# Expert tiles with f32 up products on weights loaded per tile, slots blanked in pieces, routing on GpSimd

## The chip, the core and the metric

The kernel runs on one core of a Trainium2 chip. Its engines are TensorE (PE: matmuls and transposes; PEld its weight loads), VectorE (DVE), ScalarE (ACT), GpSimd (POOL) and SyncE (SP, which issues most DMAs); each works through its own list of instructions and waits on semaphores that others raise. The metric is the device time of one execution in microseconds. Smaller is better.

## What is computed

Two layers on x of shape (4, 512, 128). Layer 0 adds causal attention (16 heads of 8) and a mixture of 8 experts, of which each token uses 2; layer 1 adds attention in a window of 32 and a feed-forward block with FP4-quantised operands. Both halves of a layer read the same normalised x.

```python
def _L0_ffn_ref(x, w_up, w_down, b_up, b_down, w_router):
    logits = jnp.einsum('bsd,ed->bse', x, w_router)
    top_vals, top_idx = jax.lax.top_k(logits, TOP_K)
    router_weights = jax.nn.softmax(top_vals, axis=-1)
    up = jnp.einsum('eud,bsd->bseu', w_up, x) + b_up
    h = jax.nn.gelu(up, approximate=False)
    down = jnp.einsum('edu,bseu->bsed', w_down, h) + b_down
    sel = jnp.take_along_axis(down, top_idx[..., None], axis=2)
    return jnp.einsum('bskd,bsk->bsd', sel, router_weights)
...
x = x + _L0_attn_ref(xn, ...) + _L0_ffn_ref(xn, ...)
xn = _layernorm(x, axis=-1)
x = x + _L1_attn_ref(xn, ...) + _L1_ffn_ref(xn, ...)
```

Here B=4 batches, T=512 tokens, D=128, E=8 experts, U=512 hidden units (UT=4 blocks of 128).

## The kernel before

The order of the work is written out by hand, engine by engine, in five stretches of the profile:

- **Projections**, to 35 us: norms, q, k, v and the router's logits.
- **attend(0)**, 35 to 222 us: 16 chunks of (batch, heads) go through a pipeline of steps k = -2 to 17. In a step TensorE scores ten fills (L1530), VectorE reduces each to its row maxima (L1213), the maxima are turned into rows (m_rows) and loaded back by SP into a ring beside q (L461), a second pass scores with them (L1536), ScalarE exponentiates (L812) and TensorE multiplies with v_aug, which GpSimd makes (L638).
- **experts**, 228 to 446 us: the tokens' rows have been sorted into slots in DRAM, in tiles of 128 rows that belong to one expert. There are 46 tiles, two halves of 23 (HT). For a tile TensorE turns the rows (turn, L1661), multiplies with the expert's w_up (up, L1664 to L1674) and, after ScalarE's gelu (L793), with its w_down (down, L1683); VectorE scales the result (L1298) and GpSimd sends it as a scatter to sums (L611). Three points per tile hold work of other kinds: in the first half attention's output projection and the quantising of layer 1's weights, in the second half attention and feed-forward parts of layer 1's first batches (shares, with the start points A_FROM and F_FROM). up of tile j, then down of tile j-1.
- **attend(1)** and the rest of layer 1, to 645 us, then its output projection.

What the change touches:

- **Router.** largest_two() (L1124) finds a token's two experts on VectorE at step -1 of attend(0); rank_choices() (L1495) on TensorE at step 0 counts them; route() (L1147) and gate() (L1180) on VectorE at step 1 make each row's slot, each tile's expert (tile_i) and the gates. ScalarE's Exp for the shares is at step 0 (L824).
- **Slots.** One DMA blanks all slots (L511), in SP's list behind the stores of q and k and ahead of attend(0).
- **Rows.** GpSimd makes and sends a row tile at each of steps 2 to 9 and two at each of 14 to 17 (make_row L585, send_row L599): x normalised, split in three bf16 parts, and 8 words of data, 200 words in all, in two indirect DMAs.
- **w_up.** It is loaded whole at the start (2 MB) into the buffer of w_down; GpSimd splits it in three bf16 parts in eight cuts (split_up_weights, L571; steps -2 to 1 and 10 to 13); w_down follows at step 15 (L466).
- **The tile's rows** are loaded by SP four tiles ahead (expert_rows L476): x_in has four buffers, and a load waits until the tile four before is turned and its owners are set. expert_sums (L495) and store_rows of layer 1 stand between these loads at some tiles.
- **up** is 24 bf16 matmuls a tile, six products of parts for each of four blocks:

```python
for u in range(UT):
    w = w_parts[:, bass.ds(e * UT + u, 1)]
    o = ps[j % 2][:, u * P:(u + 1) * P]
    for i, (p, q) in enumerate(((0, 0), (0, 1), (0, 2), (1, 0), (1, 1), (2, 0))):
        ins = pe.matmul(o, w[:, :, p].rearrange("p a d -> p (a d)"), x_t[:, j % 2, q],
                        start=(i == 0), stop=(i == 5))
```

## Time and profile before

| | us |
|---|---|
| median of 3 runs | 661.12 (660.62 to 662.45) |
| the profiled execution | 657.29 |
| its span in the profile | 655.6 |

| engine | busy us | share of the span |
|---|---|---|
| TensorE | 521.2 | 79% |
| VectorE | 415.1 | 63% |
| ScalarE | 296.5 | 45% |
| GpSimd | 228.0 | 35% |

TensorE's granted clock is 0.88 of full speed over the span. The shares are means over stretches with different limits, so a table by stretch and the timeline of single places are read below. In a timeline row the number in brackets is the idle time of the engine before the instruction and what ended it; a count such as x24 puts equal instructions in a row together. A queue's own row (SPq) spans its issues and the waits between them.

### The profile page before, as it was taken

How to read it: one execution, taken by the hardware profiler on the slowest of the kernel's cores; microseconds unless marked ns; L12 is line 12 of the kernel's file. 1: busy time of each engine (PE TensorE's matmuls, PEld its weight loads, DVE VectorE, ACT ScalarE, POOL GpSimd, SP SyncE). 2: the span in 40 equal slices, each digit the busy share in tenths (PEclk: the TensorE clock that was granted, in tenths of full speed). 3: DMA queues.
4: the chain of work that ended last, by engine and by line, in shares of the span. 5: the costliest groups of instructions: out<-in, count | busy, mean ns of one | idle time of the engine just before them, and what ended most of it. 6: DMA issues, size and time to landing. Idle time of an engine off the chain costs nothing. (4 is left out here: it accounts for less than half of the span.)

```text
span 655.6 us, 16054 instructions
## 1 busy us (share of the span) xinstructions
PE 521.2 (79%) x4988; PEld 319.7 (49%) x4988; DVE 415.1 (63%) x1335; ACT 296.5 (45%) x647; POOL 228.0 (35%) x539
## 2 busy tenths in 40 slices
PE   4761838998889795989998966886879878887896
PEld 3610313343334374868887765774334335333545
DVE  8595788989895121273338698356386795658432
ACT  2601526777777431233333663360136644463443
POOL 5023333777657886122222312112113131212120
PEclk9955579999999878989997987995569879997999
DMA  6399102222110521011122412203101301311002
GB/s 234 117 315 321 43 1 59 76 69 73 57 44 22 192 77 47 22 52 40 50 82 60 146 38 83 87 9 82 33 26 51 123 26 49 125 39 39 26 4 64
DMA packets 48242, 50.85 MB, mean 78 GB/s; under 512 B 6093, under 2 KB 40730, under 8 KB 47920
## 3 DMA queue, kind: packets, MB, share of 16 engines
q1 hardware_dynamic: 45168, 44.61, 22.2%
q0 software_dynamic: 3008, 5.39, 2.4%
q8 instruction: 38, 0.62, 0.4%
q14 instruction: 28, 0.23, 0.1%
HBM read 25.85 MB, written 24.63 MB: 77 GB/s over the span
## 5 line engine op out<-in xcount | busy, mean ns | idle before, releaser
L812 ACT ACTIVATE arena<-bank 128x512 f32<-128x512 f32 (+2 forms) x256 | 138.5, 563 | 122.9 <-PE bank L1508 121.8
L1530 PE MATMUL bank<-k_ring,q_ring 48*128 48x160 bf16 (+4 forms) x512 | 105.4, 294 | 58.5 <-DMA q_ring<-m_rows 16.0
L1213 DVE CUSTOM_DVE_ANT_0 bank<-bank,causal 128x512 f32<-128x512 f32 (+3 forms) x256 | 119.1, 518 | 22.8 <-PE bank L1530 10.4
L1530 PEld LDWEIGHTS bank<-k_ring,q_ring 48*128 48x128 bf16 x512 | 33.9, 99 | 137.9 <-issue 58.1
L1536 PE MATMUL bank<-q_ring,k_ring 51*128 51x160 bf16 (+4 forms) x512 | 99.1, 280 | 1.7 <-DMA q_ring<-m_rows 1.1
L611 POOL DMA_INDIRECT sums<-arena,own_i x46 | 47.8, 1040 | 145.4 <-DVE arena L1298 119.5
L1220 DVE TENSOR_REDUCE mx<-bank 128x3 f32<-128x480 f32 (+1 forms) x96 | 55.4, 580 | 58.1 <-PE bank L1508 53.4
L793 ACT ACTIVATE arena<-bank,b_up 128x128 f32<-128x128 f32 x184 | 52.3, 368 | 86.4 <-PE bank L1672 86.3
L661 POOL TENSOR_TENSOR mxf<-zero,mx 128x16 f32<-128x16 f32 x32 | 7.1, 221 | 228.4 <-DVE mx L1220 139.9
L1573 PE MATMUL bank<-arena,v_aug 128*32 128x160 f32 (+4 forms) x1024 | 80.9, 394 | 2.2 <-issue 2.1
L1672 PE MATMUL bank<-arena,w_words 128*128 128x128 bf16 x1104 | 79.6, 229 | 0.7 <-DVE arena L1278 0.7
L1672 PEld LDWEIGHTS bank<-arena,w_words 128*128 x1104 | 70.2, 102 | 8.6 <-issue 2.4
L1298 DVE TENSOR_SCALAR arena<-bank,own_f 128x128 f32<-128x128 f32 x46 | 16.1, 351 | 67.6 <-PE bank L1683 65.6
L1683 PE MATMUL bank<-wdn,arena 128*128 x368 | 56.1, 300 | 3.1 <-DVE arena L1298 1.8
L1683 PEld LDWEIGHTS bank<-wdn,arena 128*128 128x128 f32 x368 | 50.1, 209 | 7.4 <-issue 3.7
L1508 PE MATMUL bank<-later,identb 64*128 64x256 bf16 (+1 forms) x320 | 47.5, 261 | 0.1
L1573 PEld LDWEIGHTS bank<-arena,v_aug 128*32 128x32 f32 x1024 | 21.7, 111 | 39.8 <-issue 35.9
L1508 PE MATMUL bank<-mask_q,identb 128*128 128x480 bf16 (+1 forms) x96 | 37.9, 395 | 0.0
L1536 PEld LDWEIGHTS bank<-q_ring,k_ring 51*128 51x128 bf16 x512 | 32.7, 97 | 10.3 <-ACT arena L812 4.7
L604 POOL DMA_INDIRECT slots<-rows,slot_i x32 | 33.0, 1032 | 10.0 <-POOL rows L597 5.1
L1213 DVE DVE_READ_ACCUMULATOR2_ANT mx<- 128x1 f32 x256 | 36.2, 142 | 0.0
L1508 PE MATMUL bank<-mask_k,identb 128*128 128x480 bf16 (+1 forms) x96 | 35.4, 369 | 0.0
(252 smaller groups left out, 841.3 us busy)
## 6 DMA issues: line engine op xcount, KB each, us to landing
q_ring<-q_rows SPq DMA_DIRECT2D x64, 96.0 KB, 2.3
k_ring<-k_rows SPq DMA_DIRECT2D x64, 96.0 KB, 2.4
slots<-blank SPq DMA_DIRECT2D x1, 4600.0 KB, 17.3
arena<-slots SPq DMA_DIRECT2D x46, 100.0 KB, 2.0
wdn<-in_w_up SPq DMA_DIRECT2D x1, 2048.0 KB, 9.6
wdn<-in_w_down SPq DMA_DIRECT2D x1, 2048.0 KB, 9.8
q_rows<-parts SPq DMA_DIRECT2D x5, 384.0 KB, 2.6
k_rows<-parts SPq DMA_DIRECT2D x5, 384.0 KB, 3.2
```

The costliest lines, as they stand in the source:

```text
L604: pool.indirect_dma_start(out=slots, out_offset=bass.IndirectOffsetOnAxis(ap=slot_i[:, w, t:t + 1], axis=0), in_=rows[:, t], in_offset=Non ...
L611: pool.indirect_dma_start(out=sums, out_offset=bass.IndirectOffsetOnAxis(ap=own_i[:, j % XB], axis=0), in_=y_out[:, j % YB], in_offset=Non ...
L793: act.activation(hid[:, j % 2, u], ps[j % 2][:, u * P:(u + 1) * P], ACT.Gelu, bias=b_up[:, bass.ds(e * UT + u, 1)]).then_inc(s("gelued"), 1)
L812: act.activation(prob(n, k, f, 0, w), banks[(k * nf + f) % len(banks)][:, 0:w], ACT.Exp, scale=SCALE).then_inc(s("exped", n), 1)
L1213: ins = dve.tensor_tensor_reduce(out=bank[:, at:at + w], in0=bank[:, at:at + w], in1=causal[:, T - w:T], scale=1.0, scalar=LOWEST, op0=ALU ...
L1220: ins = dve.tensor_reduce(dst, bank[:, at:at + count * w].rearrange("p (a w) -> p a w", w=w), AX_X, ALU.max)
L1508: return pe.matmul(pieces[:, first:first + (count - 1) * stride + 1:stride], identb[rows], m[rows].unsqueeze(1).to_broadcast([rows.stop - ...
L1530: ins1 = pe.matmul(bank1[:, at:at + w], q_ring[lo:lo + KR, r1, h % PAIR, P * t:P * (t + 1)], k_ring[lo:lo + KR, r1, h % PAIR, hi - w:hi], ...
L1536: ins2 = pe.matmul(bank2[:, at:at + w], k_ring[lo:lo + KM, r2, h % PAIR, P * t:P * (t + 1)], q_ring[lo:lo + KM, r2, h % PAIR, P * t:P * t ...
L1573: ins = pe.matmul(PO[32 * h:32 * h + 32, P * t:P * t + w], v_aug[:, k % 2, t, h], prob(n, k, f, at, w), start=(t == 0), stop=(t == TB - 1) ...
L1672: ins = pe.matmul(o, w[:, :, p].rearrange("p a d -> p (a d)"), x_t[:, j % 2, q], start=(i == 0), stop=(i == 5))
L1683: ins = pe.matmul(ps[2 + j % 2][:, 0:D], hid[:, j % 2, u], wdn[:, bass.ds(e * UT + u, 1)].rearrange("p a d -> p (a d)"), start=(u == 0), s ...
```

## The change

- **up.** x and w_up are no longer split. up is four f32 matmuls on wup[:, j % 4], 256 KB of the tile's expert. SP loads it for each tile: it reads tile_i into a register and issues a DMA at that offset, ahead of the tile's x_in load. The load waits for up of the tile four before, beside the waits that the rows had. The two loads of a tile raise one semaphore, so turn and owners wait for both.
- **Turn** is one f32 transpose instead of three bf16 ones, two tiles ahead of up (PREPARED) instead of one; x_t has three buffers.
- **Rows** have 136 words and are made by two GpSimd instructions instead of six. They go out one at each of steps 2 to 13, two at 14 and 15. The 32 split instructions and the 2 MB load at the start are gone.
- **Blank** is in eight pieces on SP: two at each of steps -1 and 0, one at each of 1 to 4, behind that step's m_rows load. w_down is in four pieces at steps 9 to 12.
- **Router.** largest_two() moves into the projections, ahead of the parts of batches 2 and 3; rank_choices() follows TensorE's projections; ranks_out() (4 VectorE instructions) stands ahead of attend(0); route() and gate() run on GpSimd at steps -2 and -1, with sums of eight as folds; choice_shares() (3 VectorE instructions) is after step -2, tile_owners() (6) at step 0, split_weights(1) stays at step 1. ScalarE's Exp is ahead of attend(0), behind its waits for the stores of q and k.
- SP's attend(0) is written out instead of a loop. A_FROM, F_FROM and LOADED_AT move by one to three points or by two tiles. TensorE's wait for the last y_ready moves from the end of experts to the first fill of attend(1). The second half of the sums is read into a buffer of its own (late_y).

```diff
-ROWS_AT_STEP = {**{k: (k - 2,) for k in range(2, 10)}, **{k: (2 * k - 20, 2 * k - 19) for k in range(14, 18)}}
+ROWS_AT_STEP = {**{k: (k - 2,) for k in range(2, 10)}, **{k: (k - 2,) for k in range(10, 14)},
+                **{k: (2 * k - 16, 2 * k - 15) for k in range(14, 16)}}
...
+CHUNKS_AT = {-1: (("slots0", 0), ("slots0", 1)), 0: (("slots0", 2), ("slots0", 3)),
+             1: (("slots1", 0),), 2: (("slots1", 1),), 3: (("slots1", 2),), 4: (("slots1", 3),),
+             **{9 + i: (("wdn", i),) for i in range(CHUNKS)}}
+PREPARED = 2
...
-        A_FROM = (12, 30, 83, 101)
-        F_FROM = (15, 42, 86, 119)
+        A_FROM = (15, 33, 84, 102)
+        F_FROM = (18, 45, 87, 120)
...
-                ("wrt", wrt[:], a["w_router"]), ("wup", wup, a["w_up"]),
+                ("wrt", wrt[:], a["w_router"]),
...
+                    if j >= XB:
+                        sp.wait_ge(s("up_mm"), j - XB + 1)
+                    e = sp.value_load(tile_i[0:1, j:j + 1], min_val=0, max_val=E - 1)
+                    sp.dma_start(wup[:, j % XB], a["w_up"][:, bass.ds(e * U, U)]
+                                 ).then_inc(s(f"x_loaded{j % XB}"), 16)
                     sp.dma_start(x_in[:, j % XB], slots[j * P:(j + 1) * P]).then_inc(s(f"x_loaded{j % XB}"), 16)
...
+                    if n == 0 and k == -2:
+                        route()
...
-                        if k in CUTS_AT:
-                            split_up_weights(CUTS_AT[k])
+                        if k == -1:
+                            gate()
...
-                        if k == -1:
-                            largest_two()
-                        if k == 1:
-                            route()
-                            gate()
-                            split_weights(1)
+                    if n == 0 and isinstance(it, int) and it == 0 and k in (-2, 0, 1):
+                        (choice_shares, None, tile_owners, lambda: split_weights(1))[k + 2]()
...
                     for u in range(UT):
-                        w = w_parts[:, bass.ds(e * UT + u, 1)]
-                        o = ps[j % 2][:, u * P:(u + 1) * P]
-                        for i, (p, q) in enumerate(((0, 0), (0, 1), (0, 2), (1, 0), (1, 1), (2, 0))):
-                            ins = pe.matmul(o, w[:, :, p].rearrange("p a d -> p (a d)"), x_t[:, j % 2, q],
-                                            start=(i == 0), stop=(i == 5))
+                        ins = pe.matmul(ps[j % 2][:, u * P:(u + 1) * P], wup[:, j % XB, u * P:(u + 1) * P],
+                                        x_t[:, j % XT], start=True, stop=True)
                     ins.then_inc(s("up_mm"), 1)
```

SP's list at the start of attend(0), before (q_ring and k_ring take what was stored in q_rows and k_rows; the semaphores that a row waits for are in brackets):

```order
L511 DMA slots<-blank 5888x1x200 [waits ident_set_0]
L461 DMA q_ring<-m_rows 3x2x512 [waits m_moved_0]
L461 DMA q_ring<-m_rows 3x2x512
L448 DMA q_ring<-q_rows 48x1024 x2
L448 DMA k_ring<-k_rows 48x1024 x2
L461 DMA q_ring<-m_rows 3x2x512 [waits m_moved_0]
```

And after:

```order
L475 DMA q_ring<-m_rows 3x2x512 [waits m_moved_0,ident_set_0]
L475 DMA q_ring<-m_rows 3x2x512
L463 DMA slots<-blank 640x1x136
L463 DMA slots<-blank 768x1x136
L451 DMA q_ring<-q_rows 48x1024 x2
L451 DMA k_ring<-k_rows 48x1024 x2
L475 DMA q_ring<-m_rows 3x2x512 [waits m_moved_0]
L475 DMA q_ring<-m_rows 3x2x512
L463 DMA slots<-blank 768x1x136 x2
```

The blank stood ahead of the first m_rows load; its pieces stand behind the first, the second and later ones, each ahead of a ring load. VectorE's list between the projections and attend(0), before (L901 a part of k, L1213 the first reduces):

```order
L901 TENSOR_TENSOR arena<-arena 128x512 [waits mid_q_0]
L901 TENSOR_TENSOR arena<-arena 128x512 [waits mid_k_0]
L1338 COPY logits<-bank 128x128 [waits logit_mm_0]
L1213 ISA bank,mx<-bank,causal 128x512 [waits s_const,p1_filled_0]
L1213 ISA mx 128x1
```

And after, from the end of largest_two() on (the parts of the last two batches, ranks_out(), the first reduces):

```order
L1184 TENSOR_TENSOR tops<-tops 128x16 [waits s_chain]
L1185 TENSOR_TENSOR chosen<-top 128x2x64
L938 TENSOR_TENSOR pair<-bank,arena 128x512 [waits hi_q_0,lo_q_0,mid_q_0]
...
L942 TENSOR_TENSOR arena<-arena 128x512 [waits mid_k_0]
L1192 COPY ranks<-bank 128x144 [waits ranked_0]
L1195 TENSOR_SCALAR counts<-ranks 128x16 [waits ranks_out_0]
L1196 TENSOR_SCALAR counts<-counts 128x16 [waits s_chain]
L1197 TENSOR_SCALAR counts<-counts 128x16 [waits s_chain]
L1235 ISA bank,mx<-bank,causal 128x512 [waits p1_filled_0]
```

What stood at step -1 and what opened route() at step 1 now stands ahead of the first reduce. TensorE's list in a tile without other parts, before:

```order
L1697 TENSOR_LOAD tile_i
L1697 ISA x2
L1661 MATMUL bank<-identb,arena 128x128 [waits x_moved_0,x_loaded3_0]
L1661 MATMUL bank<-identb,arena 128x128 x2
L1672 ISA [waits gelued_0,x_moved_0]
L1672 MATMUL bank<-arena,w_words 128x128 x3
L1672 ISA
L1672 MATMUL bank<-arena,w_words 128x128 x2
```

And after:

```order
L1715 TENSOR_LOAD tile_i
L1715 ISA x2
L1681 MATMUL bank<-ident,arena 128x128 [waits x_moved_0,x_loaded3_0]
L1689 MATMUL bank<-arena,wup 128x128 [waits gelued_0,x_moved_0]
L1689 MATMUL bank<-arena,wup 128x128 x3
L1700 ISA [waits y_ready_0,gelued_0]
L1700 MATMUL bank<-wdn,arena 128x128
```

Three transposes became one, and 24 products with address instructions between them became four without.

## Rows read from the trace of the kernel before

**Rows 1.** Stretches: start:end, length us, busy of engines, clock, DMA share, GB/s.
```profile
core 0: us, PE busy (x) PEld busy (x) DVE busy (x) ACT busy (x) POOL busy (x), PEclk, DMA share, GB/s
...
228.70:251.50 22.80, 21.55 (x186) 18.39 (x184) 4.47 (x18) 7.54 (x21) 18.68 (x35) 0.85 0.24 75
251.50:260.20 8.70, 0.63 (x5) 0.38 (x5) 2.05 (x8) 0.60 (x1) 5.71 (x10) 0.77 0.16 48
96.90:205.90 109.00, 98.01 (x1118) 40.54 (x1115) 97.68 (x410) 79.06 (x146) 68.62 (x180) 0.99 0.18 57
298.00:344.60 46.60, 45.66 (x523) 37.87 (x521) 18.17 (x75) 17.34 (x62) 14.73 (x15) 1.00 0.23 63
353.00:382.00 29.00, 25.90 (x248) 22.59 (x246) 21.38 (x76) 17.45 (x39) 7.37 (x8) 0.90 0.34 103
```

**Rows 2.** Timeline, m_rows load and step 0's first matmul: start us, duration us, instruction.
```profile
51.90 10.77 SPq L461 DMA_DIRECT2D q_ring<-m_rows  x2
...
66.53 0.58 PE L1530 MATMUL bank<-k_ring,q_ring 48*128 48x512 bf16 x1 [15.15 <-DMA q_ring<-m_rows]
```

**Rows 3.** Timeline of VectorE, route()'s start and step 2's first reduce.
```profile
86.14 0.17 DVE L1155 TENSOR_SCALAR counts<-bank 128x16 f32<-128x16 f32 x1
...
96.90 0.70 DVE L1213 CUSTOM_DVE_ANT_0 bank<-bank,causal 128x512 f32<-128x512 f32 x1 [0.45 <-PE bank L1530]
```

**Rows 4.** Timeline, first tiles: GpSimd's last row, owners of a tile, down(3).
```profile
254.14 0.96 POOL L604 DMA_INDIRECT slots<-rows,slot_i  x1 [0.30 <-issue]
...
258.01 0.21 DVE L1287 TENSOR_SCALAR own_f<-arena,tile_f 128x1 f32<-128x1 f32 x1 [12.68 <-DMA sums<-arena,own_i]
...
262.94 1.16 PE L1683 MATMUL bank<-wdn,arena 128*128 x8
```

**Rows 5.** DMA issues of the page: instruction, count, KB, median us to landing.
```profile
slots<-blank SPq DMA_DIRECT2D x1, 4600.0 KB, 17.3
arena<-slots SPq DMA_DIRECT2D x46, 100.0 KB, 2.0
...
x<-in_x SPq DMA_DIRECT2D x4, 256.0 KB, 4.3
```

**Rows 6.** Timeline, VectorE's first reduce, ScalarE's first m_rows copy, largest_two().
```profile
35.40 0.69 DVE L1213 CUSTOM_DVE_ANT_0 bank<-bank,causal 128x512 f32<-128x512 f32 x1
...
51.28 0.59 ACT L817 ACTIVATE m_rows<-bank 12x512 bf16<-12x512 bf16 x1 [16.74 <-DMA k_rows<-arena]
...
52.30 0.28 DVE L1135 TENSOR_REDUCE tops<-logits 128x16 f32<-128x128 f32 x1
...
52.62 0.29 DVE L1136 TENSOR_TENSOR top<-logits,tops 128x128 f32<-128x128 f32 x1
```

**Rows 7.** Timeline, VectorE's instructions without and with GpSimd at work.
```profile
43.30 0.33 DVE L1213 CUSTOM_DVE_ANT_0 bank<-bank,causal 128x128 f32<-128x128 f32 x1
...
45.82 1.15 POOL L579 TENSOR_TENSOR wdn<-wdn,w_words 128x512 f32<-128x512 f32 x1
...
45.94 0.33 DVE L1213 CUSTOM_DVE_ANT_0 bank<-bank,causal 128x128 f32<-128x128 f32 x1
...
54.59 1.29 POOL L579 TENSOR_TENSOR wdn<-wdn,w_words 128x512 f32<-128x512 f32 x1
...
55.23 0.80 DVE L1136 TENSOR_TENSOR top<-top,tops 128x128 f32<-128x128 f32 x1
```

**Rows 8.** Timeline of TensorE, the last value products of attend(0).
```profile
222.47 3.83 PE L1573 MATMUL bank<-arena,v_aug 128*32 128x512 f32 x32 [2.11 <-issue]
```

**Rows 9.** Timeline of TensorE, one tile: its up and the down after it.
```profile
309.43 1.74 PE L1672 MATMUL bank<-arena,w_words 128*128 128x128 bf16 x24
311.14 1.15 PE L1683 MATMUL bank<-wdn,arena 128*128 x8
```

**Rows 10.** ScalarE's register load of a tile's expert: ns min/median/max.
```profile
L787 ACTq TENSOR_LOAD <-tile_i x46: 272/278/474, 226.4 to 437.2; - x46
```

**Rows 11.** Timeline of SP, between two tile loads in the second half.
```profile
367.92 2.40 SPq L424 DMA_DIRECT2D q_rows<-parts  x3
...
375.79 0.37 SPq L483 DMA_DIRECT2D arena<-slots  x1
```

More of the change, by code:

```diff
@@ L450, in load, with load_chunk @@
                                      ).then_inc(s(f"qk_loaded{r}", n), 16)
+            def load_chunk(name, i):
+                units = slice(i * E * UT // CHUNKS, (i + 1) * E * UT // CHUNKS)
+                if name == "wdn":
+                    sp.dma_start(wdn[:, units], a["w_down"][:, units]).then_inc(s_w["wdn"], 16)
+                else:
+                    half = int(name[-1])
+                    tiles = range(half * HT + i * HT // CHUNKS, half * HT + (i + 1) * HT // CHUNKS)
+                    sp.dma_start(slots[tiles.start * P:tiles.stop * P].rearrange("(p j) w -> p j w", p=P),
+                                 blank[:].unsqueeze(1).to_broadcast([P, len(tiles), ROW])).then_inc(s_w[name], 16)
             def attend(n):
@@ L472, in step @@
                                 store_rows(1, b)
-                run_steps(sp, n, step, first=1)
+                run_steps(None, n, step)
             def expert_rows():
+                sp.wait_ge(s("ranks_out"), 4)
                 for j in range(MT):
@@ new lines, in route @@
+            def route():
+                padded, start, end, _ = (counts[:, i] for i in range(4))
+                place, work, scratch = top[:, 0], top[:, 1], folded[:]
+                below = work.rearrange("p t e -> p (t e)").rearrange("p (h a e) -> p h a e", h=2, e=E)
+                pool.wait_ge(s("ranks_out"), 2)
+                for h in range(2):
+                    link(pool.tensor_tensor(below[:, h], lower[:], padded[:, h].unsqueeze(1).to_broadcast([P, E, E]),
+                                            ALU.mult))
+                fold(start.rearrange("p h e -> p (h e)"), work, scratch)
+                pool.tensor_tensor(end, start, padded, ALU.add).then_inc(s("routed"), 1)
+                pool.wait_ge(s("routed"), 1)
+                link(pool.tensor_scalar(start[:, 1], start[:, 1], float(HT * P), None, ALU.add))
+                for h in range(2):
+                    link(pool.tensor_tensor(place[:, h * HB:(h + 1) * HB], ranks[:, h, 0:HB],
+                                            start[:, h].unsqueeze(1).to_broadcast([P, HB, E]), ALU.add))
+                for w, one in enumerate(ones_of):
+                    link(pool.tensor_tensor(work, place, one, ALU.mult))
+                    fold(slot_f[:, w], work, scratch)
+                link(pool.tensor_copy(slot_i[:], slot_f[:]))
@@ new lines, in gate, with wide @@
+            def gate():
+                _, _, o1, o2 = (top[:, i] for i in range(4))
+                g1, g2 = tops[:, 3], tops[:, 4]
+                def wide(t):
+                    return t.unsqueeze(2).to_broadcast([P, NT, E])
+                pool.wait_ge(s("ranks_out"), 3)
+                link(pool.tensor_copy(meta[:, :, 2], g2))
+                link(pool.tensor_tensor(meta[:, :, 4], g1, g2, ALU.subtract))
+                link(pool.tensor_tensor(o1, o1, wide(g1), ALU.mult))
+                link(pool.tensor_tensor(o2, o2, wide(g2), ALU.mult))
+                pool.tensor_tensor(gates[:], o1, o2, ALU.add).then_inc(s("routed"), 1)
@@ L778, in experts @@
                 act.wait_ge(s_w["small"], 16 * SMALL)
-                act.wait_ge(s("routed"), 1)
+                act.wait_ge(s("ranks_out"), 4)
                 for j in range(MT):
@@ L1145, in largest_two, with ranks_out @@
                                   ).then_inc(s("m2"), 1)
-            def route():
-                ranks = MISC[:, T // 2:T // 2 + 2 * (HB + 1) * E].rearrange("p (h t e) -> p h t e", h=2, e=E)
-                padded, start, end, work = (counts[:, i] for i in range(4))
-                below = top[:, 1].rearrange("p t e -> p (t e)").rearrange("p (h a e) -> p h a e", h=2, e=E)
-                place = top[:, 0]
+            def ranks_out():
+                padded, work = counts[:, 0], counts[:, 3]
@@ L1176, in route, with choice_shares @@
-                link(dve.tensor_scalar(tile_f[:, 0], tile_f[:, 0], E - 1.0, None, ALU.min))
-                link(dve.tensor_copy(tile_i[:], tile_f[:, 0]))
-                link(dve.tensor_scalar(tile_f[:, 1], tile_f[:, 0], -1.0, float(E), ALU.mult, ALU.add))
-            def gate():
-                _, _, o1, o2 = (top[:, i] for i in range(4))
+                dve.tensor_scalar(padded, work, TWO23, None, ALU.subtract).then_inc(s("ranks_out"), 1)
+            def choice_shares():
                 _, _, ex, g1, g2, r = (tops[:, i] for i in range(6))
-                def wide(t):
-                    return t.unsqueeze(2).to_broadcast([P, NT, E])
@@ L1299, in sums_out @@
                                       ).then_inc(s("y_ready"), 1)
-                moved(0)
+                for j in range(PREPARED):
+                    moved(j)
                 owners(0)
@@ L1588, in step @@
                     for f in range(nf):
+                        if n == 1 and k == 0 and f == 0:
+                            pe.wait_ge(s("y_ready"), MT)
                         if f == 0 and alive(it, k, 0):
@@ L1688, in experts @@
                 expert = [None] * MT
-                turn(0)
+                for j in range(PREPARED):
+                    turn(j)
                 for j in range(MT):
```

184 lines of the change are left out of this document (76 added, 108 removed).

## The prediction, made before the changed kernel was run

> **What bounds the kernel now.** I read the table of stretches first, because the page's shares mix four programs. In the middle of attend(0) the bound is VectorE: 97.68 us busy of 109, with TensorE just as dense [rows 1]. In the expert tiles it is TensorE: 45.66 of 46.6 us where few other parts stand between them, 25.90 of 29 in a stretch of the second half [rows 1]. The change touches few instructions of attend(0)'s steady part, so I claim no time there; what it can win lies at the two ends of attend(0) and in the tiles. The timeline shows three places where the binding engine stands still. At attend(0)'s start TensorE waits 15.15 us for the DMA of m_rows [rows 2]. A little later VectorE works on routing instead of reduces [rows 3]. In the first tiles VectorE waits 12.68 us for a DMA that GpSimd sends late [rows 4].
>
> **A, start of attend(0).** The blank of all slots, 4600 KB in one DMA, lands 17.3 us after its issue; the m_rows load, issued behind it at 51.90, is caught, and step 0's first matmul comes at 66.53 [rows 2, 5]. Then route() and gate() hold VectorE from 86.14 until the reduces of step 2 at 96.90 [rows 3]. The change sends the blank in eight pieces, the first of them after the first m_rows load; a row has 136 words, not 200, so a pair of pieces is about 770 KB, a sixth of the old blank. It moves largest_two() ahead of the last parts of the projections, and route() and gate() to GpSimd. I rebuild VectorE's row from its first reduce, now at 35.40 [rows 6].
> - largest_two() is 14 instructions with a pitch of 0.32 us at its start [rows 6]: 4.5 us, until now hidden in the wait for m_rows; ahead of the reduces nothing hides it. ranks_out() adds four short ones, of the 0.17 us kind of the counts row [rows 3], some 0.8 us with their gaps. The logits copy was there before. So +5.3: first reduce at 40.7.
> - Step -2's reduces, 8.2 us (the old steps -2 and -1 took 35.40 to 52.30, 16.9 us with their waits [rows 6]), to 48.9. choice_shares() then waits for ScalarE's Exp, which now stands behind ScalarE's wait for the last k_rows store; that held ScalarE until 51.28 [rows 6]. The Exp with a change of its table I put at 1.5 us, an estimate from the 0.59 us of that row: 52.8. VectorE loses 3.9 us and adds 0.7: 53.5.
> - Step -1 ends at 61.7. The m_rows load, with nothing ahead of it, needs 2 to 4 us (the landings in [rows 5]) and has landed by then. Step 0 to 70.4, tile_owners() (6 instructions) to 72.6, step 1 to 82.0, split_weights(1) to 82.9.
>
> So step 2 begins at 82.9 rather than 96.9: **-14.0**. If the pieces still collide with m_rows, only the moved routing is left, some 10 us less the 5.3 and 2.9 that VectorE has more elsewhere: -2 to -4.
>
> **The port of the moved routing.** The 128x128 reduce took 0.33 us at 43.30, with GpSimd idle, and 0.33 at 45.94, in the middle of GpSimd's 1.15 us subtract [rows 7]. VectorE's two-input 128x128 comparison, though, took 0.29 us at 52.62 [rows 6] and 0.80 at 55.23, with GpSimd's subtract running into it [rows 7]. GpSimd's route() will lie beside reduces, so I charge VectorE nothing for it. The Trainium skill, "Perfetto Trace Analysis", section "Optimizing Scalar/DVE Operations", warns that the two engines share a port to SBUF, so that offloading from one to the other may not help. By that rule part of A comes back, which is the second rival.
>
> **B, end of attend(0).** GpSimd splits w_up, makes rows and builds v_aug in one queue. TensorE waits 2.11 us at 222.47, behind the last v_aug [rows 8]. A row is now 2 instructions and 2 indirect DMAs, not 6 and 2; the split is gone and the rows end at step 15, not 17: **-2.1** (0 if ScalarE is then late).
>
> **C, first tiles.** GpSimd still sends a row at 254.14, and only then the sums of the first tiles, for which VectorE waits until 258.01; TensorE is busy 0.63 of 8.7 us [rows 1, 4]. That is 8.07 lost. Down(3), at 262.94 [rows 4], comes 3.4 us after that wait, for work of 2.1 us at full clock: 1.3 more. Before it the granted clock was 0.85 over 22.8 us [rows 1]; at 1.00 that work is 3.4 us shorter. With the rows done inside attend(0) I take all three, **-12.7**; -9.3 is the low bound, since the clock may fall for another reason.
>
> **The up product.** Per tile up is 24 bf16 matmuls from 309.43 until down at 311.14, 1.71 us; down, four f32 matmuls (shown as 8) of the same 128x128 shape, takes 1.15 [rows 9]. The new up is four f32 matmuls of that shape, and down's row is the nearest there is: a gain of 0.56, and a little from one f32 transpose in place of three. I take 0.6 a tile, between 0.45 and 0.75 (up no longer computes an address from the expert's number, as down does). Where TensorE binds: tiles 0 to 3, 2.4; four of 4 to 10, 2.4; 11 to 25, 9.0; in the second half some ten of twenty, 6.0, because TensorE has slack in the others (3.1 of 29 us even in a dense stretch [rows 1]). Sum **-19.8**, from -15 to -25.
>
> **The weight load.** New on SP's queue ahead of each tile's x_in load: a wait, a register load of the tile's expert and 256 KB of w_up. The register load, by ScalarE's row for the same one, costs SP 0.28 us [rows 10]. The wait frees a buffer when up of four tiles before is done; the turn that needs both loads stands on TensorE ahead of up of two tiles before. So two tile times must hold one landing and about 2 us of issue, turn and up. The trace of before has no such load; its bounds are 2.0 us (100 KB of slots) and 4.3 (256 KB of in_x, four at once) [rows 5]. I take 2.8, nearer the first, since these go alone: two tiles need 4.8, a tile 2.4, below the 2.6 that TensorE needs. At 4.3 a tile needs 3.2 and the gain of up is void. What is queued behind a blocked SP now is weights too: from 367.92 to 375.79 SP issues stores and loads of layer 1 and nothing for a tile [rows 11]. Rows had been four tiles ahead; the turn two tiles ahead now eats half of that lead. I charge **+4**, from 0 to 8.
>
> **At nothing.** The 2 MB of w_up at the start and GpSimd's 32 split instructions lay beside work. w_down's four chunks fall in the steady part, where the DMA engines are 0.18 busy [rows 1]; a ring load behind a chunk is late by some us and is needed only a step later. y_ready's wait moves into attend(1) and ends on the same product.
>
> **The sum.** -14.0 - 2.1 - 12.7 - 19.8 + 4 = -44.6. From the profiled execution's 657.3 that gives 612.7; the median of the runs, 661.1, stands 3.8 above it, so 616.5 for the median.
>
> **Rivals.**
> 1. The weight load paces the tiles, landing at 4.3 us or later. For: 256 KB a tile through one queue into four buffers. Against: DMA engines only 0.23 and 0.34 busy there [rows 1]. Of the 19.8 some 2 stay: 634. 17%.
> 2. GpSimd slows VectorE in A. As a mechanism here: route() and gate(), 23 instructions, lie beside steps -2 and -1; if the reduces there grow by a third, 16.4 us become 22: 622. The page of the skill named above speaks for it; the equal reduces [rows 7] speak against. 5%.
> 3. Pieces of the blank still hold m_rows or the rings: A is 4, not 14: 626. For: two pieces go out right ahead of a ring load. 9%.
> 4. The f32 up is no shorter than 24 bf16 matmuls, so the tiles don't get what the change says: up's 19.8 goes to 5: 631. Against: down's row. 4%.
> 5. Slower than before, through the ring of weights: where landing takes over 7 us, two tiles need 9, a tile 4.5. The some 20 tiles that now take about 3.2 then grow by 1.3, 26 us, and that outweighs A, B and C less the blocking, 24.8. From there 661 and over. No landing of 256 KB or less is near it [rows 5]. 2%.
> 6. More than the sum: up gains 0.75 almost everywhere and SP's blocking is hidden, 9 us: 607; with tiles that TensorE binds more often than I counted, down to 600. 12%.
>
> **How the numbers follow.** The forecast, 610 to 623 by its small terms, has 51%. The range leaves out rival 5 and the far ends of rivals 1 and 6: 600 to 637. A measurement of this kernel tells about 0.3%, 2 us, from no change: faster 0.97, same 0.01, slower 0.02.
>
> **What would show it.** A: step 0's first matmul near 60 to 63, step 2's first reduce near 83, no idle of 8 us on TensorE between. B and C: no wait of VectorE on the sums in the first tiles, GpSimd's last row inside attend(0). Up: 1.0 to 1.15 us to the next down, a tile near 2.6. Weights: landing under 3 us, TensorE's turn not idle before. Wrong: turns that end their idle time on the DMA of wup, landings over 4 us, a pause in the second half where SP serves layer 1, VectorE's reduces at the start longer than 0.70.

## The result, and the profile after

The changed kernel takes 620.1 us (median of 4 runs, 619.8 to 622.9), beside 660.9 for the kernel before in the same job: a ratio of 0.940, interval 0.935 to 0.945. The forecast was 616.5 in 600 to 637. In the profiled executions the span went from 655.6 to 618.1 us, 37.5 less; the sum had said 44.6.

The page of the changed kernel, its TensorE row (busy us, share of the span, instructions) and the landings of its new DMAs (instruction, count, KB, median us to landing), beside [rows 5]:

```profile
PE 491.1 (79%) x4160; PEld 296.0 (48%) x4160; DVE 404.2 (65%) x1317; ACT 296.7 (48%) x647; POOL 183.9 (30%) x466
...
wup<-in_w_up SPq DMA_DIRECT2D x46, 256.0 KB, 2.5
...
arena<-slots SPq DMA_DIRECT2D x46, 68.0 KB, 2.8
slots<-blank SPq DMA_DIRECT2D x6, 408.0 KB, 3.2
```

GpSimd lost 44 us of work, TensorE 30; TensorE's share of the span is the same 79%. Where the time went is read from the same instruction in each kernel: VectorE's product that scales a tile's sums (L1298 before, L1314 after) at tiles 0, 3, 10, 25 and 45, and the first reduce of step 2. Times are starts in us; "gain" is the difference to before, and "new" what each stretch added to it.

| place | before | after | gain | new | forecast |
|---|---|---|---|---|---|
| step 2, first reduce | 96.90 | 82.50 | 14.4 | 14.4 | 14.0 (A) |
| tile 0, sums | 240.26 | 221.47 | 18.8 | 4.4 | 2.1 (B) |
| tile 3 | 264.14 | 234.15 | 30.0 | 11.2 | 15.1 (C and up) |
| tile 10 | 297.36 | 264.63 | 32.7 | 2.7 | 2.4 |
| tile 25 | 344.25 | 304.27 | 40.0 | 7.3 | 9.0 |
| tile 45 | 449.23 | 410.30 | 38.9 | -1.1 | 2 (6 for up, less 4) |
| end of the span | 655.6 | 618.1 | 37.5 | -1.4 | 0 |

Start of attend(0), timeline of the changed kernel, beside [rows 2, 3, 6]:

```profile
39.90 0.70 DVE L1235 CUSTOM_DVE_ANT_0 bank<-bank,causal 128x512 f32<-128x512 f32 x1
...
51.47 1.28 ACT L885 ACT_TABLE_LOAD   x1 [13.13 <-DMA k_rows<-arena]
...
53.01 0.17 DVE L1203 TENSOR_SCALAR tops<-tops 128x16 f32<-128x16 f32 x1 [4.80 <-ACT tops L885]
...
61.46 0.58 PE L1553 MATMUL bank<-k_ring,q_ring 48*128 48x512 bf16 x1 [0.25 <-DVE mx L1235]
...
82.50 0.70 DVE L1235 CUSTOM_DVE_ANT_0 bank<-bank,causal 128x512 f32<-128x512 f32 x1
```

The first reduce is at 39.90 (40.7 forecast), VectorE waits 4.80 us for the Exp and goes on at 53.01 (52.8 for the Exp forecast), step 0's first matmul is at 61.46 rather than 66.53, and ends its idle time on VectorE, no longer on the DMA of m_rows. Step 2 begins at 82.50 (82.9).

A tile among those with few other parts, and the place in the second half where SP reads back the sums, timeline of the changed kernel, beside [rows 9, 11]:

```profile
264.86 1.06 PE L1689 MATMUL bank<-arena,wup 128*128 128x128 f32 x8
...
266.72 0.34 SPq L501 DMA_DIRECT2D wup<-in_w_up  x1
...
267.49 1.06 PE L1689 MATMUL bank<-arena,wup 128*128 128x128 f32 x8
268.38 1.06 PE L1700 MATMUL bank<-wdn,arena 128*128 x8
...
272.63 0.33 PE L1681 MATMUL bank<-ident,arena 128*128 128x128 f32 x1 [0.62 <-DMA arena<-slots]
...
299.85 2.05 SPq L521 DMA_DIRECT2D arena<-sums  x4
...
307.71 0.33 PE L1681 MATMUL bank<-ident,arena 128*128 128x128 f32 x1 [3.74 <-DMA arena<-slots]
```

From up to down it is 0.89 us, where it was 1.71. Two tile times, up at 264.86 to the second up after it at 270.05, hold one load: it is issued at 266.72 when up has ended, its x_in part behind it lands near 269.9, and only then comes the turn that stands ahead of up two tiles on. TensorE's waits from 205 to 411 us are topped by that turn (us in total, times, longest):

```profile
PE bank L1681 <- DMA arena<-slots: 15.5, 16, 3.7
```

Stretches of the changed kernel (start:end, length, busy of the engines, granted clock, DMA share, GB/s): the first tiles, tiles 11 to 25, the second half.

```profile
210.20:231.70 21.50, 19.18 (x113) 15.96 (x112) 5.24 (x22) 7.97 (x22) 2.53 (x5) 0.84 0.30 92
264.80:304.30 39.50, 31.67 (x257) 28.90 (x254) 17.21 (x76) 17.53 (x62) 14.73 (x15) 1.00 0.52 153
304.30:410.30 106.00, 75.93 (x449) 67.16 (x449) 71.14 (x218) 47.54 (x123) 23.39 (x22) 0.82 0.34 103
```

And those of the kernel before that answer to the last two:

```profile
297.40:344.20 46.80, 45.99 (x528) 38.25 (x525) 18.28 (x75) 17.44 (x62) 14.73 (x15) 1.00 0.22 60
344.20:449.20 105.00, 80.35 (x783) 70.45 (x782) 76.75 (x220) 47.74 (x123) 23.36 (x22) 0.89 0.22 66
```

In tiles 11 to 25 TensorE was busy 45.99 of 46.8 us and is now busy 31.67 of 39.5: its work fell by 14.3, the time by 7.3, and the rest became waits. In the second half its work fell by 4.4 and the time rose by 1.0, at a lower granted clock, 0.82 after 0.89. A kernel that is the same from tile 25 on, a_rows_late below, took 101.1 us for this half at 0.89, so a few us there are not told by one profile of each.

### The profile page after: what moved, and what is told of

It is laid out like the page before. It is cut to its first block and busy times, and to the rows that moved or that the text cites. A ratio compares the mean times of both kernels' runs of the same rounds, so it can differ in the third digit from the quotient of the medians.

```text
span 618.1 us, 13939 instructions
## 1 busy us (share of the span) xinstructions
PE 491.1 (79%) x4160; PEld 296.0 (48%) x4160; DVE 404.2 (65%) x1317; ACT 296.7 (48%) x647; POOL 183.9 (30%) x466
## 5 line engine op out<-in xcount | busy, mean ns | idle before, releaser
L1559 PE MATMUL bank<-q_ring,k_ring 51*128 51x160 bf16 (+4 forms) x512 | 100.6, 284 | 1.7 <-DMA q_ring<-m_rows 1.1
L703 POOL TENSOR_TENSOR mxf<-zero,mx 128x16 f32<-128x16 f32 x32 | 9.8, 305 | 205.4 <-DVE mx L1242 140.4
L1700 PEld LDWEIGHTS bank<-wdn,arena 128*128 128x128 f32 x368 | 52.2, 217 | 4.5 <-issue 3.0
L1689 PE MATMUL bank<-arena,wup 128*128 128x128 f32 x368 | 53.5, 293 | 0.0
L1314 DVE TENSOR_SCALAR arena<-bank,own_f 128x128 f32<-128x128 f32 x46 | 16.1, 351 | 56.5 <-PE bank L1700 54.2
L1689 PEld LDWEIGHTS bank<-arena,wup 128*128 128x128 f32 x368 | 50.3, 210 | 1.5
L1596 PEld LDWEIGHTS bank<-arena,v_aug 128*32 128x32 f32 x1024 | 21.4, 111 | 38.5 <-issue 32.5
```

The lines of the kernel that those rows point to most:

```text
L1559: ins2 = pe.matmul(bank2[:, at:at + w], k_ring[lo:lo + KM, r2, h % PAIR, P * t:P * (t + 1)], q_ring[lo:lo + KM, r2, h % PAIR, P * t:P * t ...
L1596: ins = pe.matmul(PO[32 * h:32 * h + 32, P * t:P * t + w], v_aug[:, k % 2, t, h], prob(n, k, f, at, w), start=(t == 0), stop=(t == TB - 1) ...
L1689: ins = pe.matmul(ps[j % 2][:, u * P:(u + 1) * P], wup[:, j % XB, u * P:(u + 1) * P], x_t[:, j % XT], start=True, stop=True)
L1700: ins = pe.matmul(ps[2 + j % 2][:, 0:D], hid[:, j % 2, u], wdn[:, bass.ds(e * UT + u, 1)].rearrange("p a d -> p (a d)"), start=(u == 0), s ...
```

## The experiments

All ran beside the kernel before; what is compared is the ratio to it, since its median lay between 657 and 661 us from job to job. The sums of tiles 0, 3, 10, 25 and 45 (starts, us) and the span, each from one profiled execution, say where a difference arises. VectorE's first reduce lies between 38.5 and 39.9 in the changed kernel and its variants, though none of them changes what stands ahead of it, so a us or so at tile 0 says nothing:

| kernel | ratio (interval) | tile 0 | tile 3 | tile 10 | tile 25 | tile 45 | span |
|---|---|---|---|---|---|---|---|
| changed | 0.940 (0.935 to 0.945) | 221.5 | 234.2 | 264.6 | 304.3 | 410.3 | 618.1 |
| b_pieces | 0.991 (0.986 to 0.996) | 233.0 | 257.2 | 290.4 | 337.4 | 444.4 | 653.6 |
| a_one_blank | 0.947 (0.941 to 0.953) | 222.9 | 236.0 | 266.7 | 308.8 | 413.4 | 619.3 |
| a_eight | 0.944 (0.938 to 0.949) | 221.1 | 233.9 | 264.2 | 302.4 | 407.6 | 614.8 |
| a_turn1 | 0.936 (0.931 to 0.942) | 219.1 | 231.8 | 261.8 | 301.9 | 401.9 | 609.1 |
| a_rings6 | 0.927 (0.920 to 0.933) | 220.8 | 233.8 | 264.3 | 294.8 | 401.5 | 612.5 |
| a_shares | 0.926 (0.920 to 0.931) | 215.5 | 227.9 | 258.1 | 298.2 | 401.5 | 611.8 |
| a_rows_late | 0.936 (0.926 to 0.945) | 222.0 | 234.5 | 264.6 | 304.3 | 405.4 | 614.7 |
| a_rows_heavy | 0.968 (0.961 to 0.974) | 220.4 | 243.4 | 279.1 | 319.2 | 422.7 | 632.1 |
| a_up_twice | 0.970 (0.963 to 0.976) | 220.8 | 238.0 | 274.2 | 322.3 | 431.6 | 639.7 |
| a_points | 0.936 (0.929 to 0.943) | 220.3 | 232.6 | 263.0 | 302.1 | 409.6 | 617.7 |
| best6 | 0.924 (0.917 to 0.930) | 215.1 | 228.2 | 258.7 | 289.3 | 393.2 | 602.9 |
| best6p | 0.907 (0.899 to 0.914) | 215.4 | 228.1 | 258.3 | 288.4 | 389.2 | 593.5 |

**Blank or router?** The first pair does one half of A alone and undoes the other half.

```diff
-            sp.dma_start(slots.rearrange("(p j) w -> p j w", p=P), blank[:]...[P, MT, ROW]).then_inc(s_w["slots"], 16)
+                    for half, i in (CHUNKS_AT.get(k, ()) if n == 0 else ()):
+                        ... sp.dma_start(slots[tiles.start * P:tiles.stop * P]..., blank[:]...)
```

> The kernel before, with only the blank of the slots cut into eight pieces that stand behind the m_rows loads (rows still 200 words); router, rows, split and up product as before. Theory: of the 14.4 us that the change wins at attend(0)'s start, the part for the blank is what this kernel shows. Without the blank ahead of it the first m_rows load, issued near 52, lands near 55; largest_two() on VectorE, hidden before, ends at 58.4 at the earliest and step 0 starts there instead of at 67.3: 8 to 9 us less, 652 us, with route() and gate() still 10 us ahead of step 2's reduces. Rival: the pieces collide with m_rows and the ring loads, so step 0 starts near 65: 2 to 3 us less, 658 us.

Measured 654.4 us beside 657.3, with runs from 648 to 658; tile 0's sums are 7.3 us earlier in the profile. TensorE's timeline in this kernel, step 0's first matmul and the wait for route():

```profile
55.00 0.58 PE L1537 MATMUL bank<-k_ring,q_ring 48*128 48x512 bf16 x1 [3.54 <-DMA q_ring<-m_rows]
...
86.91 1.09 PE L1625 MATMUL bank<-ident,pair 128*128 128x128 f32 x4 [9.78 <-DVE meta L1200]
```

m_rows is no longer held: 3.54 us of waiting in place of 15.15. The 9.78 behind the routing stay. So about half of A is the blank's, as long as route() stands where it stood: 7.3 us at tile 0. Less of it is left at the end: the profiled span is 2.0 us shorter and the ratio 0.991, between what the theory (652) and the rival (658) expected.

```diff
-CHUNKS_AT = {-1: (("slots0", 0), ("slots0", 1)), 0: (("slots0", 2), ("slots0", 3)), ...
+CHUNKS_AT = {**{9 + i: (("wdn", i),) for i in range(CHUNKS)}}
...
+            sp.dma_start(slots..., blank...).then_inc(s_w["slots0"], 16)
             attend(0)
```

> The changed kernel with the blank as one DMA (3128 KB in rows of 136 words) ahead of attend(0). Theory: the blank goes out near 49 us and lands some 12 us later at 61; the first m_rows load, issued at 58 in the changed kernel, lands at 61 to 62 anyway, so step 0 is late by 0 to 2 us: 620 to 622 us. That would say that the order of the router and not the cutting is what the changed kernel lives by. Rival: the cutting is worth what it is worth in the kernel before, 8 us: 628 us.

Measured 622.5, and 1.5 us later than the changed kernel at tile 0; the intervals of the two ratios overlap. Its blank on the page, step 0's first matmul, which waits for m_rows, and the reduce behind it:

```profile
slots<-blank SPq DMA_DIRECT2D x1, 3128.0 KB, 13.5
...
62.77 0.58 PE L1553 MATMUL bank<-k_ring,q_ring 48*128 48x512 bf16 x1 [1.38 <-DMA q_ring<-m_rows]
...
63.53 0.70 DVE L1235 CUSTOM_DVE_ANT_0 bank<-bank,causal 128x512 f32<-128x512 f32 x1 [1.07 <-issue]
```

The 13.5 us of the blank lie beside the time in which VectorE waits for the Exp and does step -1. The two halves of A overlap: the pieces are worth 7 us in the old order and 1 to 2 in the new one, and their worth can't be added to that of the router. The theory held: 628, what the rival asked for, is outside the runs (619 to 625).

**What holds the tiles.** In tiles 11 to 25 a tile takes 2.64 us ((304.27 - 264.63) / 15), while turn, up and down need 1.9 to 2.0. Two kernels loosen the load of w_up in two ways:

```diff
+XB, XT, YB, WB = 4, 3, 4, 8
...
-        wup = sb("wup", [P, XB, U])
+        wup = sb("wup", [P, WB, U])
...
-                    if j >= XB:
-                        sp.wait_ge(s("up_mm"), j - XB + 1)
+                    if j >= WB:
+                        sp.wait_ge(s("up_mm"), j - WB + 1)
```

> The changed kernel with eight buffers for w_up's tiles instead of four, so that a load waits for up of eight tiles before. Theory: in tiles 11 to 25 a load starts when up of four tiles before ends, and must land before the turn that stands ahead of up two tiles before: two tile times are one load, 5.2 us, a tile 2.6 to 2.7, while up and down need about 2.0. With eight buffers the waits of TensorE's turns on these loads (15.5 us in all) go: tiles 11 to 25 at 2.0 to 2.3, 6 to 9 us less, and a few us in the second half: 609 to 614 us. Rival: GpSimd's scatter and the return of its semaphore pace the tiles at 2.6 as well: 618 to 620 us.

```diff
-PREPARED = 2
+PREPARED = 1
```

> The changed kernel with the turn one tile ahead of up instead of two (four buffers as in the changed kernel). Theory, the same ring: now three tile times are one load of 5.2 us, so the load allows 1.75 a tile and TensorE binds at 2.0 to 2.3: 6 us less in tiles 11 to 25, 612 to 616 us. Rival: up then waits for VectorE's copy of the turned rows in each tile, which the turn two tiles ahead had hidden, by about 0.5 us a tile: 620 us or more.

Both missed in these tiles: 2.54 and 2.68 us a tile; a_eight's rival, the scatter, had it right. VectorE's waits from 240 to 304 us, in the changed kernel, in a_eight and in a_turn1, one row of each (us, times, longest), and the landing of the scatters from 264 to 304 (count, median us):

```profile
DVE own_f L1303 <- DMA sums<-arena,own_i: 2.9, 4, 1.2
...
sums<-arena,own_i POOLq DMA_INDIRECT x15, 2.3
```

```profile
DVE own_f L1303 <- DMA sums<-arena,own_i: 19.1, 12, 3.5
...
sums<-arena,own_i POOLq DMA_INDIRECT x16, 3.8
```

```profile
DVE own_f L1303 <- DMA sums<-arena,own_i: 23.2, 12, 3.4
...
sums<-arena,own_i POOLq DMA_INDIRECT x15, 3.6
```

VectorE's owners of a tile wait until the scatter of the tile four before has landed, and the sums of two tiles before stand behind them on VectorE. So two tile times hold a product of sums, a scatter, its landing and the owners. In the changed kernel this loop was the shorter one, by the 2.9 us that VectorE waits for it in all; with the load loosened the scatter lands 1.3 to 1.5 us later, and the loop then takes as long as the weight load did. Why it lands later, no run shows. In a_turn1 TensorE waits besides for VectorE's copy of the turned rows, which stands behind the same owners:

```profile
PE bank L1689 <- DVE arena L1295: 7.6, 6, 2.3
```

a_turn1's profile is 2.4 us ahead of the changed kernel's at tile 25, as at tile 0, and 7.2 ahead at tile 26. The turn that waits for rows behind the read of the sums waits no less there, 4.28 us beside 3.74, but in a_turn1 TensorE has one more up and down behind it when it stops. That was not the place I had named: 614.0 lies in the 612 to 616 expected, and not for the reason given. By the ratios the two kernels are hardly told apart.

```diff
-XB, XT, YB = 4, 3, 4
+XB, XT, YB = 6, 3, 6
...
+        y_out = sb("y_out", [P, YB, D])
```

> The changed kernel with six buffers instead of four for everything that a tile holds: its rows, its part of w_up, its owners and its sums (with semaphores of their own). Theory: with eight weight buffers alone the tiles 11 to 25 stayed at 2.7 us on average, because VectorE's owners wait for the scatter of the tile four before, and the sums of the tile after stand behind that wait; one scatter with landing and owners, about 5.2 us, then takes two tile times. With six buffers it takes four tile times, 1.3 a tile, and the weight load the same: tiles 11 to 25 fall to the 2.0 to 2.2 us that TensorE needs, 7 to 9 us less: 609 to 613 us. Rival: something else with the same period holds them (GpSimd's issue of the scatters, or TensorE's own), so they stay at 2.6: 617 to 620 us.

Measured 612.3, ratio 0.927: 2.03 us a tile, 9.5 us ahead at tile 25. With both loops loosened, TensorE in this stretch of a_rings6 is busy throughout:

```profile
264.80:294.80 30.00, 29.91 (x256) 29.11 (x254) 15.50 (x75) 17.33 (x62) 14.72 (x15) 1.00 0.56 161
```

So loosening the load alone shows next to nothing, and loosening all of a tile's buffers frees both loops; no kernel loosens the scatter alone. Right behind the stretch 4.77 us go to the turn that waits for rows behind the read of the sums; six buffers don't hide that.

**The price of up.**

```diff
-                    for u in range(UT):
+                    for u in (*range(UT), *range(UT)):
                         ins = pe.matmul(ps[j % 2][:, u * P:(u + 1) * P], wup[:, j % XB, u * P:(u + 1) * P],
...
```

> The changed kernel with the four up products of every tile done twice into the same place (the result is the same). Theory: up is on the path only where TensorE is. In tiles 11 to 25, which are held at 2.65 us by loads and scatters while TensorE needs 2.0, 0.9 us more make 2.9 and cost 0.25 to 0.4 a tile, 4 to 6 us; in the first eleven tiles most of 0.9 each, 6 to 9 us; in the second half TensorE waits for VectorE between tiles, 2 to 6 us: 633 to 640 us. Rival: TensorE binds the tiles throughout, 46 by 0.9 is 41 us: 660 us.

Measured 640.8, 20 us more. From the sums of tile 0 to tile 10 it costs 10.2 us (the whole of the 0.9 a tile, and more), in 11 to 25 it costs 8.4 (0.56 a tile), and in the twenty tiles of the second half 3.2 of some 18. The stretches of this kernel, tiles 11 to 25 and the second half:

```profile
274.20:322.30 48.10, 43.87 (x378) 42.29 (x376) 16.80 (x75) 17.64 (x62) 14.73 (x15) 1.00 0.45 133
322.30:431.60 109.30, 86.24 (x601) 77.78 (x601) 71.08 (x218) 47.64 (x122) 23.22 (x22) 0.92 0.32 97
```

TensorE is busy 10 us more in the second half and the half is 3 us longer, but at a granted clock of 0.92, beside 0.82. Beside a_rows_late's 101.1 us at 0.89 (next) it is 8 us longer, for 16 us more of TensorE's work. So half of such work at most reaches the time there.

**Rows.**

```diff
-ROWS_AT_STEP = {**{k: (k - 2,) for k in range(2, 10)}, **{k: (k - 2,) for k in range(10, 14)},
-                **{k: (2 * k - 16, 2 * k - 15) for k in range(14, 16)}}
+ROWS_AT_STEP = {**{k: (k - 2,) for k in range(2, 10)}, **{k: (2 * k - 20, 2 * k - 19) for k in range(14, 18)}}
```

> The changed kernel with the rows at the steps of the kernel before (one at each of 2 to 9, two at each of 14 to 17) instead of done by 15. Theory: what removed the 8 us stall in the first tiles is that a row is 3.8 us of GpSimd, not 5.5, and the split is gone; GpSimd then falls behind by 1 to 2 us a step in the last four, some 6 us in all, of which the first tiles see 2 to 5: 622 to 625 us. Rival: the steps alone did it, and the stall comes back whole: 628 to 631 us. Third: rows have so much room that nothing changes: 620 us.

Measured 619.1; tiles 0 to 25 are within 1 us of the changed kernel's. The third expectation: the steps alone do nothing, because GpSimd ends its last row near 222 us, just when tile 0's sums come (222.0). From there on the two kernels are the same, and yet this execution is 4.9 us ahead at tile 45. Its second half:

```profile
304.30:405.40 101.10, 69.74 (x449) 61.46 (x449) 71.14 (x218) 47.54 (x122) 23.38 (x22) 0.89 0.34 106
```

The granted clock is 0.89 where the changed kernel's was 0.82, TensorE is busy 6.2 us less and the half is 4.9 shorter. So the change alone does not set the lower clock, and by this execution the half is 3.9 us shorter than before, at the clock of before. Then the instructions come back too, at the late steps:

```diff
+                link(pool.tensor_copy(spare_b[:, 0], row[:, 0:D]))
+                link(pool.tensor_tensor(spare[:, 0], row[:, 0:D], spare_b[:, 0], ALU.subtract))
+                link(pool.tensor_copy(spare_b[:, 1], spare[:, 0]))
+                link(pool.tensor_tensor(spare[:, 1], spare[:, 0], spare_b[:, 1], ALU.subtract))
                 pool.tensor_copy(row[:, D:ROW], meta[:, t]).then_inc(s("row_made"), 1)
```

> The changed kernel with the rows at the steps of the kernel before and with the four GpSimd instructions per row that the change took away put back (into a spare buffer; the rows themselves are unchanged). The late steps alone changed nothing. Theory: the stall of the first tiles comes from what a row costs GpSimd: 5.5 us again, two a step with v_aug, over 11 us in steps of 8.9, so GpSimd ends its rows some 20 us after attend(0), sums 2 or 3 come 8 to 12 us late, and the kernel takes 628 to 632 us. Rival: the stall of the kernel before came from the split at steps 10 to 13, which is not put back here: 619 to 622 us.

Measured 636.8, above the 628 to 632 expected. It arises between tiles 0 and 5: at tile 5 this kernel is 14.3 us behind the changed one, at the end of the span 14.0. The waits of VectorE (205 to 270 us) and of TensorE (195 to 270) in this kernel:

```profile
DVE own_f L1308 <- DMA sums<-arena,own_i: 12.6, 2, 12.0
...
PE bank L1433 <- DVE x L1098: 8.3, 1, 8.3
```

These are the stalls of before, 12.68 and 8.07 us [rows 1, 4], to within 0.7 us: some 1.7 us more of GpSimd a row (a pitch of 5.47 instead of 3.72), at the late steps, bring back C. The split of w_up, which the rival blamed, isn't needed for it.

**The start's new wait, and the points.**

```diff
-                    ... k in (-2, 0, 1):
-                        (choice_shares, None, tile_owners, lambda: split_weights(1))[k + 2]()
+                    ... k in (-1, 0, 1):
+                        (choice_shares, tile_owners, lambda: split_weights(1))[k + 1]()
```

> The changed kernel with choice_shares() on VectorE one step later, after step -1 instead of step -2. Theory: VectorE's wait of 4.8 us for ScalarE's Exp, as the prediction charged it, is real and on the path: step 0 begins 4 to 5 us earlier, near 57.5 instead of 61.9, and the kernel takes 615 to 616 us. Rival: step 0 is held by the load of m_rows, which ScalarE can't copy before its Exp: step 0 near 61, 619 to 620 us.

Measured 611.5, ratio 0.926, below the 615 to 616 expected; tile 0 is 6.0 us earlier, of which 1.4 are there at the first reduce (38.48). Step 0's first matmul in this kernel:

```profile
55.58 0.60 PE L1553 MATMUL bank<-k_ring,q_ring 48*128 48x512 bf16 x1
```

At 55.58 instead of 61.46, with no wait ahead of it. Less those 1.4 that is 4.5: the 4.8 us were on the path, and ScalarE's m_rows copy follows its Exp at once.

```diff
-        A_FROM = (15, 33, 84, 102)
-        F_FROM = (18, 45, 87, 120)
+        A_FROM = (12, 30, 83, 101)
+        F_FROM = (15, 42, 86, 119)
...
-        LOADED_AT = HT + 5
+        LOADED_AT = HT + 7
```

> The changed kernel with the start points of layer 1's parts and the tile of the sums' load as in the kernel before (A_FROM 12, 30, 83, 101; F_FROM 15, 42, 86, 119; HT + 7). Theory: the second half of the tiles is bound by the chain of layer 1's parts on VectorE, which the change starts one tile later; the half took 105.0 us before and 106.0 after although up is shorter, and attend(1) with the end 206.3 and 207.8. With the old points both come back: 617 to 619 us. Rival: the later points are needed because the sums arrive late; then VectorE waits for their load and it is 620 to 623 us.

Measured 618.9, ratio 0.936: no difference that the intervals tell. The sums are read two tiles later, and with four buffers VectorE waits for them; the second half is 1.4 us longer in this profile. The first sum of layer 1 in a_points and, below, in best6p:

```profile
307.59 0.69 DVE L1341 TENSOR_TENSOR x<-x,arena 128x512 f32<-128x512 f32 x1 [4.71 <-DMA arena<-sums]
```

```profile
289.93 0.69 DVE L1349 TENSOR_TENSOR x<-x,arena 128x512 f32<-128x512 f32 x1 [1.03 <-DMA arena<-sums]
```

The two last runs put together what had helped, without and with the old points.

> The changed kernel with six buffers for all that a tile holds, and choice_shares() one step later. Theory: the two gains lie in different stretches and add: 9 from the tiles, 5 to 8 from attend(0)'s start: 602 to 606 us. Rival: the gain in the tiles is lost at the load of the sums, where tile 26 already took 8.3 us with six buffers: 608 to 611 us.

> The kernel with six buffers and later shares, and with the points and the tile of the sums' load as in the kernel before. Theory: 1 to 3 us less than without the points: 600 to 604 us. Rival: no difference, since VectorE's chain then starts on sums that are not there yet.

best6 (a_rings6 with a_shares) took 607.0, a little over its range: at tile 25 the gains add up, 15.0 us, and at the end of the span 15.2 are left. best6p took 596.3, ratio 0.907, below its range: 64 us under the kernel before, and the fastest here. With six buffers SP is ahead, the sums are read 17 us earlier than in a_points (1.03 us of waiting), and the old points take work out of attend(1). Its last stretch, that of best6 and that of a_points:

```profile
389.20:593.40 204.20, 170.02 (x1568) 85.85 (x1568) 123.75 (x285) 88.98 (x179) 38.64 (x148) 0.87 0.18 55
```

```profile
393.20:602.80 209.60, 173.63 (x1568) 87.24 (x1568) 127.75 (x288) 89.12 (x179) 38.86 (x147) 0.86 0.18 54
```

```profile
409.50:617.60 208.10, 173.62 (x1568) 87.42 (x1568) 123.91 (x286) 89.08 (x179) 39.26 (x148) 0.85 0.18 54
```

VectorE has 4.0 us less there, as in the kernel before, and the stretch is 5.4 shorter. But a_points has as little of VectorE's work there and its stretch is not shorter than the changed kernel's 207.7, so these 4 us are not shown to be the cause. What the ratios show is that the old points, which I had put down as at nothing, gain with six buffers (0.907 after 0.924) and not measurably with four.

## Why the prediction was right, and where its steps failed

The time lay in the range and 0.6% over the forecast. Some of that closeness is luck: the forecast added the 3.8 us by which the median before stood above its profiled execution, and the changed kernel's profiled execution (619.8) stands at its median, so that a sum 7.1 us too large missed by only 3.6. The steps, in their order:

- **A, 14.0 forecast, 14.4 measured.** The chain held link by link, the wait for the Exp too. The statement that without the pieces only 2 to 4 us would be left was wrong: a_one_blank begins step 2 at 83.20 and keeps 13.7 of the 14.4. I had not seen that the new wait for the Exp hides the blank.
- **The port.** Right: the reduce of 128x384 took 0.57 us at 41.51, with route() on GpSimd, and 0.57 at 47.33, with GpSimd idle.

```profile
41.50 0.21 POOL L594 TENSOR_TENSOR counts<-folded 128x16 f32<-128x16 f32 x1
41.51 0.57 DVE L1235 CUSTOM_DVE_ANT_0 bank<-bank,causal 128x384 f32<-128x384 f32 x1 [0.20 <-PE bank L1553]
...
47.33 0.57 DVE L1235 CUSTOM_DVE_ANT_0 bank<-bank,causal 128x384 f32<-128x384 f32 x1
```

  The warning of the Trainium skill, "Perfetto Trace Analysis", section "Optimizing Scalar/DVE Operations", that moving work between VectorE and GpSimd might not help, does not fit this trace for reduces out of PSUM (0.57 us either way), and the second rival, for which it spoke, did not come.
- **B, 2.1 forecast, 4.4 measured.** The wait for v_aug went, and the 32 value products behind it took 2.36 us instead of the 3.83 of [rows 8]. I had counted the wait and not the slow products after it.
- **C, 12.7 with 2.4 for up forecast, 11.2 measured.** The cause was right: a_rows_heavy brings the stall back. The failed part is the 3.4 us for the clock. In the first tiles the granted clock is 0.84 after and was 0.85 before, and down(0) takes 1.91 us where downs at a granted clock of 1.00 take 1.06:

```profile
219.52 1.91 PE L1700 MATMUL bank<-wdn,arena 128*128 x8
```

  The text had named -9.3 as the bound for that case, and without the 3.4 the sum gives 11.7.
- **Up in tiles 11 to 25, 9.0 forecast, 7.3 measured.** Two errors went against each other. TensorE needs 1.9 to 2.0 us a tile, not 2.6: up takes 0.89 instead of the 1.1 that I took from down, and down itself, from its start to the next instruction, fell from 1.14 (at 304.81 in the kernel before) to 0.89 (at 269.78 in a_rings6, where nothing waits). And the tile is then bound by what I had below it, the weight load at 2.6 instead of 2.4, with the scatter of the sums close behind it, which the prediction did not have at all. Rival 1 named the right mechanism, but it does not need a late landing: w_up lands in 2.5 us. It is the sum of issue, landing and turn over two tiles.
- **Up in the second half, 6.0 forecast.** With the 4 us charged to the weight load 2 were forecast; measured are -1.1, and 3.9 by a_rows_late's execution, so one profile doesn't settle the size. The reading behind it was too simple: a stretch in which TensorE is busy 25.90 of 29 us [rows 1] is not one that it binds throughout. From the kernel before to a_rows_late, at the same granted clock, TensorE is busy 10.6 us less in this half and 3.9 reach the time.
- **The weight load behind SP's other work, 4 forecast.** The wait exists, 3.74 us, but at the read of the sums and not at the stores of layer 1. What it is worth in the half can't be told from the gain of up.
- **At nothing.** The later points put 3.9 us of VectorE's work into attend(1) (123.96 us busy before, 127.90 after), and the end gave back 1.4. That the one is the cause of the other isn't shown: with the old points a_points has 123.91 there and its end is no shorter.

The sum of the slips, +2.3 for B, -3.9 for C, -1.7 and -3.1 for the tiles, -1.4 for the end and 0.7 for the small ones, is the 7.1 us by which the span fell short. What stays open: what sets the granted clock in the second half. It is 0.82 in the changed kernel and 0.89 in the kernel before, but also 0.89 in a_rows_late, 0.81 in a_one_blank and 0.92 in a_up_twice; so it is not the change alone, and no run tells what it is. And w_up kept whole in SBUF, without a load per tile, wasn't tried.

## What to carry to other kernels

When a change makes a bound engine's work shorter, work out what each loop of buffers allows, every semaphore that comes back through a DMA included, before crediting the whole gain; a second loop can come forward as soon as the first is loosened, and here only loosening both showed what they held. A busy share of 0.9 does not say that an engine binds: adding work to it, or taking some away, shows how much of it reaches the time. Gains of one stretch overlap: the worth of the cut blank at tile 0 was 7 us or 1.5 us, depending on what else had been moved. And before a difference of a few us in a stretch is explained, a second execution of the same instructions should say how much that stretch varies: here 4.9 us of 106.

## What the runs showed of the hardware

- Four f32 products of 128x128 at fixed addresses took 0.89 us from up to down, where 24 bf16 products, with instructions that compute addresses between them, took 1.71 in a row of tiles and 1.34 in some others (at 248.44, for one); down, whose instructions are the same in both kernels, fell from 1.14 to 0.89 from its start to the next instruction as its neighbour changed. TensorE's rows of before were longer than the products alone.
- GpSimd's scatter of a tile's sums, 0.98 us of issue, landed 3.6 to 3.8 us after its issue (median) once the weight load was loosened, and 2.3 in the changed kernel; with four buffers a tile then took 2.5 to 2.7 us, with six 2.03.
- With a DMA of 4600 KB ahead of the m_rows load TensorE waited 15.15 us for that load, with its pieces behind it 3.54; in the new order, with 3128 KB ahead of it, 1.38.
- The same instructions of the second half ran at a granted clock of 0.82 in one execution and 0.89 in another: TensorE was busy 75.93 and 69.74 us, and the half took 106.0 and 101.1.
